# Expert weights split into 16-bit halves ahead of time, and expert tiles in 16-bit halves with a deeper gather ring

## The chip, the cores and the metric

The kernel runs on one core of one Trainium2 chip. The metric is the device time of one execution in microseconds, from the median of several runs. Besides these runs there is one profiled execution, whose trace is used for all durations below. Engines are named as in the trace: PE is TensorE (PEld its weight loads), DVE is VectorE, ACT is ScalarE, POOL is GpSimd, and SP is the engine that issues most DMAs.

## The reference, cut to what matters

The input is an image of 64 x 64 = 4096 tokens with 512 channels. A block of attention with four heads and relative positions is added to it; then each token is normalised, its channel 0 picks one of eight bins, and the token is multiplied by the 512 x 512 matrix of its bin. That product is added to the token.

```
y = x[..., INDEX]
mem = jnp.sum(y[..., None] > BINS, axis=-1)
for k in range(N_BINS):
    sel = (memf == k)[:, None].astype(x.dtype)
    out = out + sel * (xf @ W[k])
...
x = x + _L0_conv_ref(_ln_c(x), L0_conv_w_qkv, L0_conv_rel_height, L0_conv_rel_width)
t = _to_tokens(x)
t = t + _L0_ffn_ref(_ln_t(t), L0_ffn_W)
```

## The kernel before, in words

The kernel has three stages, one block of code each, and all engines meet at a barrier between two of them.

**project** normalises eight blocks (`tb`) of 512 tokens and makes q, k and v. Each block has twelve outputs (`idx` 0 to 11). For each, PE runs `product` (twelve matmuls: four chunks of 128 channels, each in three parts of a product of split numbers, in `split_product`), ACT writes the high half (`high`) and DVE the low half (`low`) of the result, and SP stores both. Behind outputs 1 to 4 PE also makes the products with the relative positions (`relative`). Behind output 3 DVE takes the statistics of the next block, behind output 6 it normalises it (`normalise`: five small operations and four that write `p_xn`), and behind outputs 7 to 10 PE turns the four parts of the next block (`turn`); the first `turn` waits for the first part of `p_xn`. POOL does one thing here: it subtracts the high from the whole weights for k and v, at the start. The eight blocks are three passes of a loop of two, and two written out.

**attend** is the attention, written out in full. Its last steps are an addition of the input by DVE (`a_o_out`), statistics, and a store of the sum by SP (`store_out`). SP waits at its end until every store has landed (`stored`), and so holds the barrier.

**bin_experts** has a chain that ends in row numbers, and a loop over tiles. DVE makes one long chain of small operations that counts tokens per bin and gives each token a place; `f_in_tile`, `f_number_in_tile` (by POOL) and `f_in_lane` are tables of zeros, ones and numbers, and 32 matmuls into `f_slot_ps` turn them into lists of rows, one column per tile. Meanwhile SP loads the eight expert matrices into `f_w_rest`, ACT copies their high parts into `f_w_hi`, and `low_w` subtracts, three times on POOL and five times on DVE. Then there are 40 tiles of 128 tokens. For each, POOL gathers 128 rows of h1 by an indirect DMA (`gather`), DVE normalises (`f_xf`), PE turns (`f_turn`), ACT and DVE write high and low halves (`f_xfhi`, `f_xflo`, fp32r), PE makes twelve matmuls (`f_bank`), DVE adds the input (`f_res`) and POOL scatters the rows (`scatter`). The order on each engine is that of the code. The gather of tile j+3 (`RING` is 4) is issued when the result of tile j-1 is done. PE's `one` turns tile j+1 before it multiplies tile j, and the product waits until the weights of its bin are ready:

```
bin_no = pe.value_load(tile_bin[0:1, bass.ds(j, 1)], min_val=0, max_val=BINS - 1)
pe.wait_ge(w_lo_done, bin_no + 1)
pe.wait_ge(lo_done, j + 1)
```

## Time and profile before

| | |
|---|---|
| median of 3 runs | 2064.02 us (2058.85 to 2070.46) |
| the profiled execution, its time | 2063.11 us |
| its span, from the first to the last instruction | 2061.3 us |
| mean granted TensorE clock | 0.979 of full |
| busy: PE, DVE, ACT, POOL | 92%, 78%, 72%, 53% of the span |
| project | to about 361 us |
| attend | about 364 to 1859 us |
| bin_experts | 1861.9 us to the end |

How to read it: shares of busy time are averages over stages that differ. The three stages follow one another with a barrier in between, so each is read for itself: what is gained in one is gained in the whole, unless the time at its end is set by something else. Matmuls are pipelined; what one of them costs is the distance from its start to the start of the next, not its duration.

### The profile page before, as it was taken

The page shows a single profiled execution, that of the slowest core. Times are in us where ns is not written, and L with a number is a line of the kernel's source. Part 1 is how long each engine was busy: PE and PEld are TensorE (multiplying, and loading weights), DVE is VectorE, ACT ScalarE, POOL GpSimd, SP SyncE. Part 2 cuts the span into 40 slices and gives each one's busy share as a digit, 9 for nine tenths or more (in the row PEclk, how much of TensorE's full clock was granted, in tenths as well). Part 3 has the DMA queues.
Part 4 walks back from the last instruction along what each step waited for, and adds up shares of the span by engine and source line. Part 5 has one row for each costly group of instructions (what it writes and reads, how often), then busy time and mean ns, then how long its engine had stood idle before and what let it go on. Part 6 is the DMA issues. An engine that isn't in the chain of part 4 may idle for free. (4 is left out here: it accounts for less than half of the span.)

```text
span 2061.3 us, 37590 instructions
## 1 busy us (share of the span) xinstructions
PE 1903.4 (92%) x12708; PEld 1353.1 (66%) x12709; DVE 1612.0 (78%) x2737; ACT 1483.7 (72%) x2084; POOL 1091.7 (53%) x675
## 2 busy tenths in 40 slices
PE   4999999799999989999998999999899999981997
PEld 3777777366666655666665566666566666661776
DVE  5443442799999978999998899999889999977664
ACT  3333333698999978989998799999889999973111
POOL 1000000866666655766666566666566666624454
PEclk9999999899999999999999999999999999995999
DMA  4445545899999999999999999999999999996343
GB/s 154 151 137 160 166 148 164 177 181 192 188 187 188 192 213 187 191 182 194 187 187 218 200 184 185 189 189 191 211 211 187 186 187 190 188 169 189 112 144 97
DMA packets 1090341, 368.70 MB, mean 179 GB/s; under 512 B 979070, under 2 KB 1069694, under 8 KB 1090176
## 3 DMA queue, kind: packets, MB, share of 16 engines
q1 hardware_dynamic: 1083776, 347.65, 85.5%
q0 software_dynamic: 6400, 18.92, 2.9%
q8 instruction: 94, 1.54, 0.3%
q14 instruction: 71, 0.58, 0.1%
HBM read 72.84 MB, written 60.85 MB: 65 GB/s over the span
## 5 line engine op out<-in xcount | busy, mean ns | idle before, releaser
L713 POOL TENSOR_TENSOR a_pos<-bias_by_column,bias_by_row 128x1024 f32<-128x1024 f32 x512 | 973.0, 1901 | 812.0 <-DVE a_tops L884 453.0
L900 DVE SCALAR_TENSOR_TENSOR a_r<-a_pair,a_r 128x1024 f16<-128x1024 f32 x512 | 624.5, 1220 | 94.2 <-ACT a_r L842 86.6
L884 DVE CUSTOM_DVE_ANT_0 a_rows<-a_pair,a_pos 128x1024 f32<-128x1024 f32 x512 | 624.9, 1220 | 49.7 <-PE a_pair L69 32.9
L832 ACT ACTIVATE a_pair<-a_rows,a_neg_top,scales 128x1024 f32<-128x1024 f32 x512 | 619.4, 1210 | 46.0 <-DVE a_tops L884 45.6
L842 ACT ACTIVATE a_r<-a_pair 128x1024 f16<-128x1024 f32 x512 | 522.6, 1021 | 49.3 <-issue 23.1
L67 PE MATMUL a_o<-a_p,a_v 128*128 128x256 f16 x1792 | 489.1, 273 | 35.7 <-DMA a_p<-a_r 35.6
L69 PE MATMUL a_o<-a_p,a_v 128*128 128x256 f16 x1792 | 489.3, 273 | 0.0
L68 PE MATMUL a_o<-a_p,a_v 128*128 128x256 f16 x1792 | 489.3, 273 | 0.0
L67 PE MATMUL a_pair<-k,q 128*128 128x512 f16 x1024 | 391.3, 382 | 27.9 <-DVE a_r L900 11.2
L68 PE MATMUL a_pair<-k,q 128*128 128x512 f16 x1024 | 391.1, 382 | 0.0
L69 PE MATMUL a_pair<-k,q 128*128 128x512 f16 x1024 | 390.9, 382 | 0.0
L67 PEld LDWEIGHTS a_o<-a_p,a_v 128*128 128x128 f16 x1792 | 175.4, 98 | 79.6 <-issue 42.6
L436 DVE SCALAR_TENSOR_TENSOR p_out<-p_bank,scales,p_out 128x512 f16<-128x512 f32 x96 | 72.0, 750 | 193.8 <-ACT p_out L359 193.8
L359 ACT ACTIVATE p_out<-p_bank,scales 128x512 f16<-128x512 f32 x96 | 66.0, 688 | 186.9 <-PE p_bank L69 186.9
L68 PEld LDWEIGHTS a_o<-a_p,a_v 128*128 128x128 f16 x1792 | 175.4, 98 | 37.3
L852 ACT ACTIVATE a_p_tail<-a_turn 128x512 f16<-128x512 f16 x256 | 152.0, 594 | 63.5 <-PE a_turn L787 52.4
L69 PEld LDWEIGHTS a_o<-a_p,a_v 128*128 128x128 f16 x1792 | 175.6, 98 | 20.6
L69 PEld LDWEIGHTS a_pair<-k,q 128*128 128x128 f16 x1024 | 100.8, 98 | 122.8 <-issue 3.5
L67 PEld LDWEIGHTS a_pair<-k,q 128*128 128x128 f16 x1024 | 100.6, 98 | 106.1 <-issue 16.1
L68 PEld LDWEIGHTS a_pair<-k,q 128*128 128x128 f16 x1024 | 100.8, 98 | 67.8 <-issue 1.9
L787 PEld LDWEIGHTS a_turn<-a_ident_half,a_r 128*128 128x128 f16 x1024 | 79.1, 98 | 64.2 <-DVE a_r L900 3.8
L1173 ACT ACTIVATE f_xfhi<-f_turn 128x512 fp32r<-128x512 f32 x40 | 24.0, 599 | 124.1 <-PE f_turn L1131 124.1
(154 smaller groups left out, 2371.3 us busy)
## 6 DMA issues: line engine op xcount, KB each, us to landing
rel_products<-p_rel SPq DMA_DIRECT2D x32, 512.0 KB, 3.1
p_x<-x_t SPq DMA_DIRECT2D x8, 1024.0 KB, 5.8
q_halves<-p_out SPq DMA_DIRECT2D x32, 256.0 KB, 2.6
k_halves<-p_out SPq DMA_DIRECT2D x32, 256.0 KB, 2.6
v_halves<-p_out SPq DMA_DIRECT2D x32, 256.0 KB, 2.3
q<-q_halves SPq DMA_DIRECT2D x32, 256.0 KB, 3.9
k<-k_halves SPq DMA_DIRECT2D x16, 512.0 KB, 5.1
a_v<-v_halves SPq DMA_DIRECT2D x16, 512.0 KB, 5.0
```

Of the source, the lines that this page charges most:

```text
L67: pe.matmul(out, w_lo, m_hi, start=first, stop=False)
L68: pe.matmul(out, w_hi, m_lo, start=False, stop=False)
L69: return pe.matmul(out, w_hi, m_hi, start=False, stop=last)
L359: act.activation(half_of(idx, 0), whole_of(idx), ACT.Copy, scale=scale_of(idx)).then_inc(hi_done, 1)
L436: dve.scalar_tensor_tensor(out=half_of(idx, 1), in0=whole_of(idx), scalar=scale_of(idx), in1=half_of(idx, 0), op0=ALU.mult, op1=ALU.subtra ...
L713: pool.tensor_tensor(pos[c][:, :].rearrange("p (x y) -> p x y", y=SIDE), lw[own][:, k, :].unsqueeze(1).to_broadcast([P, CH // SIDE, SIDE]) ...
L787: mm = pe.transpose(tail_ps[:, k * P:(k + 1) * P], r_both[c + i][:, BY_DMA, half, :], ident_half[:, :])
L832: act.activation(weights_of(like, s)[:, :], rows[s][:, :], ACT.Exp, bias=neg_top[:, t:t + 1], scale=scales[:, TRUE_LOGITS:TRUE_LOGITS + 1] ...
L842: act.activation(r_both[c][:, :, 0, :], weights_of(like, s)[:, :].rearrange("p (j k) -> p j k", k=P), ACT.Copy, scale=2.0 ** P_UP).then_in ...
L852: act.activation(p_tail[like % 2][:, c:c + 2, :, own].rearrange("p c s q -> p (c s) q"), tail_ps[:, :].rearrange("p (x q) -> p x q", q=P), ...
L884: dve.tensor_tensor_reduce(rows[s][:, :], score_of(like, s)[:, :], pos[c][:, :], 1.0, -3.0e38, ALU.add, ALU.max, tops[:, t, c:c + 1]) \
L900: dve.scalar_tensor_tensor(out=r_both[c][:, :, 1, :], in0=weights_of(like, s)[:, :].rearrange("p (j k) -> p j k", k=P), scalar=2.0 ** P_UP ...
```

## The change

- In **project** POOL loads the eight expert matrices in 32 pieces of 128 x 512, twice. After the first load DVE takes each piece's largest absolute value (`see_piece`), behind one output each, from block 0, output 4 on, through block 2. In block 3 a common power of two comes from these (`largest_bin`, `spread_bin`, `scale_bins`, two more transposes on PE). After the second load ACT writes the scaled high half of each piece in float16 (`high_piece`) and DVE the low half (`low_piece`), from block 4, outputs 3 and 4 on, through block 6. POOL stores both halves in `w_halves` in HBM. POOL's DMAs are all issued from its own queue. The loop over blocks is written out.
- At the end of **attend** SP no longer waits for the stores. POOL waits for them in bin_experts, ahead of its first gather.
- In **bin_experts** the weights come as halves, one DMA of 128 x 8 KB per matrix: two right after the store of the norms, six after the second gather has landed. SP itself counts `w_ready` up, behind all eight issues. `low_w` and the copies by ACT are gone. The tables for the row numbers are float16, `f_number_in_tile` has two parts, one by DVE and one by ACT, and `f_in_lane` is made in two parts of 16 columns. The tiles' halves are float16, scaled by 2^11, and the result is scaled back. `RING` is 8 instead of 4, so rows are gathered seven tiles ahead. The 40 tiles are written out.

```diff
@@ project, POOL
+                def load_piece(unit):
+                    if unit >= BUFS + PIECES:
+                        pool.wait_ge(bin_lo_done, unit - BUFS - PIECES + 1)
+                    elif unit >= BUFS:
+                        pool.wait_ge(bin_seen, unit - BUFS + 1)
+                    k, c = divmod(unit % PIECES, CC)
+                    pool.dma_start(piece(unit), w_bins[k, c * P:(c + 1) * P, :]).then_inc(bin_loaded[unit % BUFS], 16)
+                def store_piece(i):
+                    k, c = divmod(i, CC)
+                    pool.wait_ge(bin_lo_done, i + 1)
+                    pool.dma_start(w_dram[k, :, c * 2 * C:(c + 1) * 2 * C], w_out[i % OUT_BUFS][:, :, :].rearrange("p s n -> p (s n)")) \
+                        .then_inc(bin_stored[i % OUT_BUFS], 16)
+                pool.wait_ge(w_lo_done, 1)
+                pool.wait_ge(w_lo_rest_done, 2)
+                pool.wait_ge(largest_done, 4)
+                for unit in range(PIECES):
+                    load_piece(unit)
+                for i in range(PIECES + STORE_LAG):
+                    if i < PIECES:
+                        load_piece(PIECES + i)
+                    if i >= STORE_LAG:
+                        store_piece(i - STORE_LAG)
@@ project, ACT and DVE
+                    act.activation(w_out[i % OUT_BUFS][:, 0, :], piece(unit), ACT.Copy, scale=w_scale[:, 0:1]).then_inc(bin_hi_done, 1)
...
+                def see_piece(unit):
+                    dve.wait_ge(bin_loaded[unit % BUFS], 16 * (unit // BUFS + 1))
+                    dve.tensor_reduce(w_seen_by[:, unit:unit + 1], piece(unit), AX.X, ALU.max, apply_absolute_value=True) \
+                       .then_inc(bin_seen, 1)
+                def low_piece(i):
+                    dve.wait_ge(bin_hi_done, i + 1)
+                    dve.scalar_tensor_tensor(out=w_out[i % OUT_BUFS][:, 1, :], in0=piece(PIECES + i), scalar=w_scale[:, 0:1],
+                                             in1=w_out[i % OUT_BUFS][:, 0, :], op0=ALU.mult, op1=ALU.subtract) \
+                       .then_inc(bin_lo_done, 1)
@@ attend, SP
-                sp.wait_ge(stored, GROUPS * 16)
@@ bin_experts
-    RING = 4
+    RING = 8
+    FIRST_BINS = 2
-        w_hi = sb("f_w_hi", [P, BINS, CC, C], F32R)
-        w_rest = sb("f_w_rest", [P, BINS, CC, C])
+        w = sb("f_w", [P, BINS, CC, 2, C], F16)
-        xf_hi = [sb(f"f_xfhi{i}", [P, CC, P], F32R) for i in range(2)]
-        xf_lo = [sb(f"f_xflo{i}", [P, CC, P], F32R) for i in range(2)]
+        xf_hi = [sb(f"f_xfhi{i}", [P, CC, P], F16) for i in range(2)]
+        xf_lo = [sb(f"f_xflo{i}", [P, CC, P], F16) for i in range(2)]
@@ bin_experts, SP
+                sp.wait_ge(route_step, NORMED)
+                sp.dma_start(h1_dram[:, C:].rearrange("(t p) c -> p t c", p=P), norm[:, :, :]).then_inc(norm_stored, 16)
                 for k in range(BINS):
+                    if k == FIRST_BINS:
+                        sp.wait_ge(gathered[1], 16)
+                    sp.dma_start(w[:, k, :, :, :].rearrange("p c s n -> p (c s n)"), w_dram[k]).then_inc(w_loaded[k], 16)
+                for k in range(BINS):
+                    sp.wait_ge(w_loaded[k], 16)
+                    sp.sem_inc(w_ready, 1)
@@ bin_experts, POOL
-                for k in range(EARLY):
-                    low_w(pool, k, w_lo_done)
-
-                pool.wait_ge(route_step, PLACED + 1)
-                pool.tensor_tensor(number_in_tile[:, :, :], in_tile[:, :, :],
-                                   numbers.unsqueeze(2).to_broadcast([P, JT, TILES]), ALU.mult).then_inc(numbered, 1)
+                pool.wait_ge(h1_stored, 16 * GROUPS)
...
-                low_w(pool, BINS - 1, last_w_done)
@@ bin_experts, PE
-                    pe.wait_ge(w_lo_done, bin_no + 1)
+                    pe.wait_ge(w_ready, bin_no + 1)
```

Three places show what this moves. DVE in project, block 0, before: behind the low half of output 6 (`p_out2`) come the small operations of `normalise` that end in `p_xn`, the tile that PE turns (register operations between the rows are left out).

```order
L436 SCALAR_TENSOR_TENSOR p_out2<-p_bank2,scales,p_out2 128x512
...
L413 RECIPROCAL p_rstd<-p_dev 128x4
...
L415 TENSOR_TENSOR p_newton<-p_rstd 128x4
...
L417 SCALAR_TENSOR_TENSOR p_newton<-p_mv,p_newton 128x4
...
L420 TENSOR_SCALAR p_newton<-p_newton 128x4
```

The same place on DVE now:

```order
L507 SCALAR_TENSOR_TENSOR p_out1<-p_bank1,scales,p_out1 128x512
L512 TENSOR_REDUCE p_w_seen_by<-p_w_raw0 128x1
L507 SCALAR_TENSOR_TENSOR p_out2<-p_bank2,scales,p_out2 128x512
L512 TENSOR_REDUCE p_w_seen_by<-p_w_raw0 128x1
L484 RECIPROCAL p_rstd<-p_dev 128x4
L486 TENSOR_TENSOR p_newton<-p_rstd 128x4
L488 SCALAR_TENSOR_TENSOR p_newton<-p_mv,p_newton 128x4
```

One reduction of a piece now stands between each low half and what follows it, and so one between output 6 and `normalise`.

POOL in bin_experts before, from its setting of constants to its first scatter, `f_h` being the gathered rows:

```order
L1086 MEMSET f_above 128x32
L1087 MEMSET f_above 128x32
L1052 TENSOR_TENSOR f_w_rest<-f_w_rest,f_w_hi 128x2048 x2
L1092 TENSOR_TENSOR f_number_in_tile<-f_in_tile,f_steps 128x1280
L1099 DMA f_h<-h,f_from 128x514 x3
L1052 TENSOR_TENSOR f_w_rest<-f_w_rest,f_w_hi 128x2048
L1099 DMA f_h<-h,f_from 128x514 x2
L1104 DMA out<-f_res,f_to 4096x512
```

And now:

```order
L1191 MEMSET f_above 128x32
L1192 MEMSET f_above 128x32
L1199 DMA f_h<-h,f_from 128x514 [waits f_from_done,h1_stored,f_norm_stored]
L1199 DMA f_h<-h,f_from 128x514 [waits f_from_done] x7
L1199 DMA f_h<-h,f_from 128x514 [waits f_res_done,f_from_done]
L1204 DMA out<-f_res,f_to 4096x512
```

POOL's four operations on tensors are gone from here, and eight gathers stand ahead of the first that waits for a result.

SP at the end of attend and in bin_experts before:

```order
L648 DMA h<-a_o_out 128x4x128 [waits a_o_done]
L625 UNCONDITIONAL_BRANCH [waits a_stored]
L1067 UNCONDITIONAL_BRANCH [waits barrier_Pool_Activation_PE_DVE_SP_release]
L1069 DMA f_steps<-steps 128x239
L1070 DMA f_tri_raw<-tri 128x256
L1072 DMA f_w_rest<-w_bins 128x4x512 x3
L1077 DMA h<-f_norm 128x32x2 [waits f_route_step]
L1072 DMA f_w_rest<-w_bins 128x4x512 x5
```

And now:

```order
L762 DMA h<-h_out 128x4x128 [waits a_o_done]
L739 UNCONDITIONAL_BRANCH
L1171 UNCONDITIONAL_BRANCH [waits barrier_Pool_Activation_PE_DVE_SP_release]
L1173 DMA f_steps<-steps 128x240
L1174 DMA f_tri_raw<-tri 128x256
L1176 DMA h<-f_norm 128x32x2 [waits f_route_step]
L1180 DMA f_w<-w_halves 128x4096 x2
L1180 DMA f_w<-w_halves 128x4096 [waits f_gathered1]
L1180 DMA f_w<-w_halves 128x4096 x5
L1169 UNCONDITIONAL_BRANCH [waits f_w_loaded0,f_w_loaded1,f_w_loaded2,f_w_loaded3,f_w_loaded4,f_w_loaded5,f_w_loaded6,f_w_loaded7]
```

The wait for the stores is gone, the store of the norms stands ahead of all weights, and six of the eight loads of weights stand behind the second gather.

## Rows read from the trace of the kernel before

**Rows 1.** All waits of PE from 31 to 360 us: total us, times, longest.

```profile
PE p_turn L288 <- DVE p_xn L425: 2.1, 7, 0.3
```

**Rows 2.** Groups to 330 us: count | busy us, mean ns | idle before, releaser.

```profile
L436 DVE SCALAR_TENSOR_TENSOR p_out<-p_bank,scales,p_out 128x512 f16<-128x512 f32 x86 | 64.5, 749 | 168.1 <-ACT p_out L359 168.1
...
L455 DVE TENSOR_REDUCE p_largest<-p_w_raw 128x1 f32<-128x2048 f32 x3 | 6.7, 2278 | 0.0
```

**Rows 3.** Timeline where attend ends: start us, us; DMAs on h to landing.

```profile
1858.13 0.37 SPq L648 DMA_DIRECT2D h<-a_o_out  x1
...
DMA to landing us min/median/max: 3.2/4.3/16.2
...
1858.25 0.49 DVE L931 BATCH_NORM_STATS2 h_stats<-a_o_out 128x6 f32<-128x128 f32 x2
...
1861.92 0.35 SPq L1069 DMA_DIRECT2D f_steps<-steps  x1
```

**Rows 4.** Timeline of DVE, 1870 to 1889 us.

```profile
1870.84 4.79 DVE L1240 TENSOR_TENSOR f_ends<-f_ends 128x8 f32<-128x8 f32 x3
1875.67 4.43 DVE L1245 TENSOR_SCALAR f_starts<-f_ends 128x8 f32<-128x8 f32 x1
...
1882.81 1.49 DVE L1267 TENSOR_TENSOR f_in_tile<-f_tile_f,f_steps 128x1280 f32<-128x1280 f32 x1
1884.22 4.42 DVE L1270 TENSOR_TENSOR f_in_lane<-f_lane_f,f_steps 128x4096 fp32r<-128x4096 f32 x1
```

**Rows 5.** Timeline of POOL, 1871 to 1904 us.

```profile
1871.10 8.96 POOL L1052 TENSOR_TENSOR f_w_rest<-f_w_rest,f_w_hi 128x2048 fp32r<-128x2048 f32 x2 [8.38 <-ACT f_w_hi L1185]
...
1900.87 0.95 POOL L1099 DMA_INDIRECT f_h<-h,f_from  x1 [0.30 <-issue]
1902.13 0.95 POOL L1099 DMA_INDIRECT f_h<-h,f_from  x1 [0.30 <-issue]
1903.10 4.50 POOL L1052 TENSOR_TENSOR f_w_rest<-f_w_rest,f_w_hi 128x2048 fp32r<-128x2048 f32 x1
```

**Rows 6.** Timelines of PE and DVE up to the first product.

```profile
1890.98 6.99 PE L1161 MATMUL f_slot_ps<-f_number_in_tile,f_in_lane 128*128 128x40 f32 x32 [23.85 <-POOL f_number_in_tile L1092]
...
1903.13 5.22 DVE L1298 TENSOR_SCALAR f_xf<-f_h 128x512 f32<-128x512 f32 x2 [4.51 <-DMA f_h<-h,f_from]
...
1908.04 1.94 PE L1131 MATMUL f_turn<-identity,f_xf 128*128 128x128 f32 x8 [10.07 <-DVE f_xf L1298]
1910.74 0.79 PE L67 MATMUL f_bank<-f_w_hi,f_xflo 128*128 x1 [0.76 <-DVE f_xflo L1303]
```

**Rows 7.** First matmuls of tiles 1, 4, 5 and 38 on PE.

```profile
1915.96 0.48 PE L67 MATMUL f_bank<-f_w_hi,f_xflo 128*128 x1
...
1928.39 0.48 PE L67 MATMUL f_bank<-f_w_hi,f_xflo 128*128 x1
...
1931.62 0.48 PE L67 MATMUL f_bank<-f_w_hi,f_xflo 128*128 x1
...
2044.70 0.50 PE L67 MATMUL f_bank<-f_w_hi,f_xflo 128*128 x1
```

**Rows 8.** Three matmuls from start to start: fp32r in a tile, f16 in attend.

```profile
1963.00 0.39 PE L67 MATMUL f_bank<-f_w_hi,f_xflo 128*128 x1
...
1963.70 0.40 PE L67 MATMUL f_bank<-f_w_hi,f_xflo 128*128 x1
...
603.62 0.38 PE L67 MATMUL a_pair<-k,q 128*128 128x512 f16 x1
...
604.27 0.38 PE L67 MATMUL a_pair<-k,q 128*128 128x512 f16 x1
```

**Rows 9.** SP's issues of the loads of weights.

```profile
1862.80 1.53 SPq L1072 DMA_DIRECT2D f_w_rest<-w_bins  x3
...
1865.82 17.70 SPq L1072 DMA_DIRECT2D f_w_rest<-w_bins  x5
```

**Rows 10.** Idle time of DVE ahead of users of the gathered rows: us, times.

```profile
DMA f_h<-h,f_from: 13.1, 21
```

More of the change, by code:

```diff
@@ L102, in project @@
     NORM = 2 * TPB + 5 + TPB
+    PIECES = BINS * CC
+    BUFS = 3 * CC
+    OUT_BUFS = 8
+    STORE_LAG = 4
+    slots = [(tb, idx) for tb in range(NB) for idx in range(OUTS)]
+    SEEN_AT = {at: i for i, at in enumerate(slots[4:4 + PIECES])}
+    SCALED_IN = 3
+    HIGH_AT = {at: i for i, at in enumerate(slots[4 * OUTS + 3:4 * OUTS + 3 + PIECES])}
+    LOW_AT = {at: i for i, at in enumerate(slots[4 * OUTS + 4:4 * OUTS + 4 + PIECES])}
+    assert max(SEEN_AT) < (SCALED_IN, 0) and max(LOW_AT) < (NB - 1, 0)
     with ExitStack() as ctx:
@@ L129, in project @@
         rel = [sb(f"p_rel{i}", [P, TPB, REL]) for i in range(2)]
+        w_seen_by = sb("p_w_seen_by", [P, PIECES])
+        w_out = [sb(f"p_w_out{i}", [P, 2, C], F16) for i in range(OUT_BUFS)]
+        w_power = sb("p_w_power", [P, 1])
+        w_inverse = sb("p_w_inverse", [P, 1])
         largest = sb("p_largest", [P, P])
@@ L168, in project @@
         rel_stored = [sem(f"p_rel_stored{i}") for i in range(2)]
+        bin_loaded = [sem(f"p_bin_loaded{i}") for i in range(BUFS)]
+        bin_seen = sem("p_bin_seen")
+        bin_hi_done = sem("p_bin_hi_done")
+        bin_lo_done = sem("p_bin_lo_done")
+        bin_stored = [sem(f"p_bin_stored{i}") for i in range(OUT_BUFS)]
+        w_largest_done = sem("p_w_largest_done")
+        w_scale_step = sem("p_w_scale_step")
+        w_scale_done = sem("p_w_scale_done")
         def half_of(idx, s):
@@ L178, in whole_of, with piece @@
             return own if idx < 2 * HEADS else own.rearrange("p (h d) -> p h d", h=HEADS)
+        def piece(unit):
+            i = unit % BUFS
+            return w_raw[i // CC][:, i % CC, :]
         def scale_of(idx):
@@ L185, in all_blocks @@
             def all_blocks(eng, one):
-                with eng.Fori(0, NB // 2 - 1) as m:
-                    one(m * 2, 0, True, True)
-                    one(m * 2 + 1, 1, True, True)
-                one(NB - 2, 0, True, False)
-                one(NB - 1, 1, False, False)
+                for tb in range(NB):
+                    one(tb, tb % 2, tb < NB - 1, tb < NB - 2)
             @block.sync
@@ L270, in _ @@
                     sp.wait_ge(rel_stored[i], 16 * (NB * HEADS // 2 + 1))
+                for i in range(OUT_BUFS):
+                    sp.wait_ge(bin_stored[i], 16 * (PIECES // OUT_BUFS))
             @block.gpsimd
@@ L954, in _, with bin_experts @@
                 all_blocks(dve, one)
-def bin_experts(nc, sem, h1_dram, stats, first, mv, w_bins, steps_in, tri_in, ident, out):
-    RING = 4
+def bin_experts(nc, sem, h1_dram, h1_stored, stats, first, mv, w_dram, w_scale, steps_in, tri_in, ident, out):
+    RING = 8
+    FIRST_BINS = 2
     assert TILES % RING == 0
-    EARLY = 2
+    GROUPS = HEADS * NB
+    PARTS = 2
     with ExitStack() as ctx:
@@ L1047, in bin_experts @@
         scattered = [sem(f"f_scattered{i}") for i in range(RING)]
[L1049 to L1053 removed]
         def all_tiles(eng, one):
[L1057 removed]
+            for j in range(TILES):
                 one(j, j % RING)
[L1059 to L1063 removed]
         with nc.Block() as block:
@@ L1182, in _ @@
                 act.activation(tri[:, :], tri_raw[:, :], ACT.Copy).then_inc(tri_done, 1)
-                for k in range(BINS):
-                    act.wait_ge(w_loaded[k], 16)
-                    act.activation(w_hi[:, k, :, :], w_rest[:, k, :, :], ACT.Copy).then_inc(w_hi_done, 1)
+                for half, whole in ((lane_numbers_half, lane_numbers), (tile_numbers_half, tile_numbers), (rows_up_half, rows_up)):
+                    act.activation(half[:, :], whole, ACT.Copy).then_inc(halved, 1)
+                act.wait_ge(route_step, PLACED + 1)
+                act.activation(number_in_tile[:, :, 1, :], in_tile[:, :, :], ACT.Copy, scale=row_in).then_inc(numbered, 1)
                 all_tiles(act, high)
@@ L1324, in one @@
                         normalise(j + 2, (i + 2) % RING)
-                    if not before and j == 0:
-                        for k in range(EARLY + 2, BINS - 1):
-                            low_w(dve, k, w_lo_done)
-                        dve.wait_ge(last_w_done, 1)
-                        dve.sem_inc(w_lo_done, 1)
-                dve.wait_ge(slots_done, 2)
+                dve.wait_ge(slots_done, 3)
                 for j in range(RING - 1):
@@ L1373, in metaformer_block @@
             ahead = (k_sb, q_sb, lw, lh, k_loaded, q_loaded, bias_loaded)
-            project(nc, sem, x_t, w_qkv_t, rel_t, ident_in, ident, scales, q_dram, k_dram, v_dram, rel_dram, *ahead)
-            attend(nc, sem, q_dram, k_dram, v_dram, rel_dram, x_t, h1_dram, stats, first, mv, ident, scales, *ahead)
-        bin_experts(nc, sem, h1_dram, stats, first, mv, w_bins, steps, tri, ident, out)
+            project(nc, sem, x_t, w_qkv_t, rel_t, ident_in, ident, scales, q_dram, k_dram, v_dram, rel_dram,
+                    w_bins, w_dram, w_scale, *ahead)
+            attend(nc, sem, q_dram, k_dram, v_dram, rel_dram, x_t, h1_dram, stats, first, mv, ident, scales,
+                   o_out, h1_stored, *ahead)
+        bin_experts(nc, sem, h1_dram, h1_stored, stats, first, mv, w_dram, w_scale, steps, tri, ident, out)
 def kernel(x, L0_conv_w_qkv, L0_conv_rel_height, L0_conv_rel_width, L0_ffn_W):
```

152 lines of the change are left out of this document (100 added, 52 removed).

## Prediction

> **What bounds the kernel now.** I read three stages apart. In project I asked first what PE waits for: in 330 us it waits 2.1 us in all, seven times 0.3 us, each time for DVE's normalised tile ahead of the first turn of a block [rows 1]. So PE sets this stage, and DVE has room everywhere but at that place. Attend is not touched but for its last wait. In bin_experts I read the timelines. Its chain of small operations on DVE holds four on 8 columns that last 4.79 us (three) and 4.43 us (one) [rows 4], while POOL subtracts weights from 1871.10 to 1880.06 [rows 5]. The first product starts at 1910.74 [rows 6], 49 us after the stage began at 1861.92 [rows 3]. After it, tile 1 starts at 1915.96 and tile 38 at 2044.70, which is 128.74 us for 37 tiles or 3.48 us each; undisturbed neighbours stand 3.23 us apart (1928.39, 1931.62) [rows 7]. The difference is mostly the gather: DVE stood 13.1 us idle, 21 times, for gathered rows [rows 10], and a late tile delays PE's turn.
>
> **Project: a cost.** 32 reductions and 32 low halves are added on DVE, 32 high halves on ACT, 96 DMAs on POOL. A reduction of 2048 columns takes 2278 ns [rows 2], so one of 512 takes 0.57 us; a low half of 512 columns takes 0.75 us [rows 2]. ACT's copies are of the same size and stand where it is idle. These hide behind PE, whose outputs are at least twelve matmuls or 2.8 us apart (0.70 us for three [rows 8]) and 3.43 us on average (329 us for 96 [rows 1]), except the one that stands between output 6 and `normalise`: there DVE is already 0.3 us late [rows 1], so it is added in full. That is blocks 0, 1 and 2 with 0.57 each and blocks 4, 5 and 6 with 0.75 each: 3.96 us. If the cover at the other outputs were gone, all 64 would cost 42 us, but nothing else waits there. The two transposes on PE cost 0.24 us each at half clock (1.94 us for 8) [rows 6], and I take 0.6 for the two with their waits. Sum +4.6 us, bounds 0 and +8. For POOL's direct DMAs there is no row; its indirect ones start 1.26 us apart [rows 5]. In the second pass a load and a store per output are 2.5 us, below the spacing of outputs, and the loads run four outputs ahead. The first pass has outputs 0 to 4 of block 0, over 11 us, to land its first piece, and then one piece per output against 1.26 us. So I take nothing for them, with the rival below. The loop written out costs nothing: PE shows no wait at its ends [rows 1].
>
> **The barrier: a gain.** The last store of h is issued at 1858.13 and lands no sooner than 3.2 us later, at 1861.33; the next stage starts at 1861.92, so the barrier itself takes 0.6 us. Other work ends with DVE at 1858.74 [rows 3]. With SP's wait gone the stage starts at 1859.35: 2.5 us. POOL's wait for the stores in its place is covered by over 20 us of routing.
>
> **Routing: a gain.** POOL has nothing on tensors here any more. The four operations on 8 columns end at 1880.10, 9.26 us after their start [rows 4]; by the nearest rows one costs 0.25 us (two statistics in 0.49 [rows 3]), so together 1.0: 8.2 us gained, 7.3 were they twice as long. Behind them, `f_in_tile` starts at 1882.81 and takes 1.49, `f_in_lane` starts at 1884.22 and takes 4.42 [rows 4]. Before, PE's 32 matmuls start when POOL's table is ready, at 1890.98, and end 6.99 us later, at 1897.97 [rows 6]. Now, on the same clock of the trace, DVE makes its part of the number table from 1884.2 until 1885.7 (1.49), half of `f_in_lane` until 1887.9 and the rest until 1890.1. ACT's part runs beside it. PE does 16 matmuls from 1887.9 on and 16 from 1890.1 on. One costs 0.218 us now (6.99 / 32); with 16-bit weights I take 0.15, between that and the 0.11 that half of an f16 matmul of 512 columns takes (0.65 us for three [rows 8]). The last ends at 1890.1 + 2.4 = 1892.5 instead of 1897.97: 5.4 us gained, bounds 4.3 and 6.1. One more small operation on DVE behind them takes back 0.3.
>
> Here a rule of the Trainium skill is weighed. The row shows about one element per 1.08 ns for a table with a repeated operand (4.42 us for 4096) [rows 4], in fp32; these tables are float16 now. By the Trainium skill's "Vector Engine (DVE) Microarchitecture Reference", section 5.1, a two-source operation on 16-bit data runs at double rate only with inner steps of one, and one with an operand read again and again (step 0) ran at single rate. By that rule the tables cost what they cost before, which is what the sum has; at double rate they would end about 3.7 us sooner. No row of this trace shows such a float16 table.
>
> **From the gather to the first product: a gain with a new wait.** Before, the first rows are there at 1903.13 and the product starts at 1910.74, 7.6 us later [rows 6]. The two `f_xf` lasted 5.22 us beside POOL's subtraction of 4.50 us [rows 5, 6]; without it one takes at most 0.75, as the low halves do [rows 2], PE's first turn starts some 0.8 us after the rows, not 4.9, and turn to product is 2.7 us as now. That would be 3.5 us. But now SP waits for the second gather (1.26 us later [rows 5]), then issues six loads and only then counts `w_ready`. Three free issues took 1.53 us [rows 9], so six take 3.1; with two hand-overs of 0.1 the first product starts 4.5 us behind the rows. PE waits there, and behind it every tile. Gain 7.6 - 4.5 = 3.1 us; bounds 4.1 (no wait) and -6 (rival 1). The gathers of tiles 2 to 6 are needed later than the loads slow them, and at the worst pace, 17.70 us for five issues or 3.5 us each [rows 9], a matrix comes as fast as a tile is done, while a bin has several tiles.
>
> **Tiles: the largest gain.** In a tile, three fp32r matmuls take 0.70 us from start to start and three f16 ones 0.65 [rows 8]; twelve save 0.20 us. The turns stay fp32. So the undisturbed tile goes from 3.23 to 3.03 us. With gathers seven tiles ahead nothing comes late: a gather and a scatter cost POOL 2.5 us per tile, below 3.03. DVE has its res, low half, normalise and two casts, at most 3 x 0.75 of the p_out row [rows 2] and 0.3 for the casts, 2.55 us, so PE keeps the pace. 37 tiles: 128.74 - 37 x 3.03 = 16.6 us. Tile 0 runs at the half clock in both, 5.2 us to tile 1 [rows 6, 7]. The last product saves 0.2. Bounds: 3.23 per tile if f16 buys nothing (9.2 us gained), 2.94 if the switch from turns to product also shortens, whose first matmul lasts 0.48 instead of 0.39 [rows 7, 8] (19.9).
>
> **Sum.** +4.6 - 2.5 - 8.2 - 5.4 + 0.3 - 3.1 - 16.6 - 0.2 = -31.1 us. The profiled execution took 2063.1 us (span 2061.3), which gives 2032.0; the median of the runs is 0.9 above it, and I say **2032.5 us**.
>
> **Rivals.**
> 1. SP's issues block. Before, five issues of 1 MB behind one another took 17.70 us, since the queue was full [rows 9]. If six of 1 MB block alike, at 3.5 us instead of 0.5 for each beyond the third, `w_ready` comes 9 us later. For it: that row. Against: there each load was four runs of 2 KB per partition and a store of 4096 tiny runs stood between them; now it is one run of 8 KB. Time 2041.
> 2. The tile stays near 3.3 us, since DVE's chain res, low half, normalise is bound by hand-overs from PE and ACT, not by its 2.55 us. For it: at 3.23 us DVE needed nearly the whole period when gathers were late. Against: most of its idle time is ahead of a product's end. 37 x 0.25 = 9 us: time 2042.
> 3. Slower than before: POOL's issue of pieces is the bound of project. If a piece's load or store costs POOL c and a DVE wait for it sits in front of every low half, the second pass takes 32 x 2c against 32 outputs of 3.43 us on average (a block of 41.1 us / 12). It starts to cost at c = 1.7 and eats the 31 us at c = 2.2; the first pass would need 3.4. At c = 2.3 the time is 2032 + 37 = 2069. Against: 1.26 us for an indirect one [rows 5]. The Trainium skill's "DMA: Bandwidth & Descriptors", section "SWDGE vs HWDGE vs iDMA", says that POOL writes its descriptors into SBUF state that DVE locks it out of in two-port modes, which would lengthen c while DVE normalises; no row of before shows it.
> 4. The change does not do what it says: 16-bit products take as long as fp32r ones. 37 x 0.20 = 7.4 us: time 2040. Against: the two pitches [rows 8].
>
> **How the numbers follow.** Forecast 0.74 (its own range 2025 to 2039); rival 1 0.09; rival 2 0.08; rival 3 0.04; rival 4 0.05. The likeliest one's range comes from the bounds: tiles +7 and -3, project +3.5 and -4.6, slots and tables about 2 either way, not all at one end. 8 in 10 need rivals 1 and 2 in part: **2024 to 2044**. About 0.5% (10 us) is what a measurement of this kernel can tell from no change. Faster by more than that is all but rival 3 and the tail: 0.94; same 0.02; slower 0.04.
>
> **What would show it.** Right: no wait of PE on DVE in project but at the first turns, there 0.9 to 1.0 us in six blocks; bin_experts starting 0.6 us after attend's last work; four short operations on `f_ends` and `f_starts`; the first product waiting for SP; tiles 3.03 us apart from the second to the last. Wrong: PE waits in project for a low half that waits for a piece, an issue of a weight load over 1 us after the second gather, or tiles over 3.1 us apart with DVE busy ahead of each turn.

## The result, and the profile after

The kernel after has a median of 2036.61 us (2034.61 to 2038.6, 4 runs), the kernel before 2063.41 us beside it (2058.85 to 2070.46, 4 runs). The ratio is 0.9868 with a 95% interval of 0.985 to 0.9887: 1.3% faster. The profiled execution took 2034.61 us, its span is 2032.8; before they were 2063.11 and 2061.3. Forecast were 2032.5 us in a range of 2024 to 2044, with 0.94 on faster.

The span fell by 28.5 us. I cut both traces at the same events (the last low half of project, the last statistics of attend, the first instruction of the next stage, DVE's reading of the slots into `f_from_all`, the first normalised rows, the first products of tiles 0, 1 and 38), so that the pieces add up to the whole:

| from, to | before | after | change | forecast |
|---|---|---|---|---|
| start, last low half of project | 360.08 | 365.53 | +5.45 | +4.6 |
| to attend's last statistics | 1498.17 | 1500.64 | +2.5 | 0 |
| to the next stage | 3.71 | 0.80 | -2.9 | -2.5 |
| to the slots | 36.16 | 21.46 | -14.7 | -13.6 |
| to the first rows | 5.01 | 5.47 | +0.5 | +0.3 |
| to the first product | 7.61 | 4.82 | -2.8 | -3.1 |
| to tile 1 | 5.22 | 5.35 | +0.1 | 0 |
| to tile 38 | 128.74 | 112.48 | -16.3 | -16.6 |
| to the end | 16.6 | 16.25 | -0.4 | -0.2 |

**Project.** All waits of PE from 31 to 366 us (total, times, longest). The first row answers to [rows 1]; the second is at the start of project in both kernels.

```profile
PE p_turn L340 <- DVE p_xn L496: 5.4, 7, 0.9
PE p_relps L396 <- DVE p_spread L578: 4.5, 1, 4.5
PE p_relps L68 <- ACT p_rel L426: 0.8, 1, 0.8
```

The wait for the normalised tile went from 2.1 to 5.4 us, as the forecast had it. The third row is new. It comes from ACT, which waited 5.5 us, four times, for the store of `p_rel` to land before it wrote the buffer again. These stores land later than before, beside the new traffic on POOL's queue: count, KB each, median us to landing; after first, before second.

```profile
p_w_raw<-w_bins POOLq DMA_DIRECT2D x64, 256.0 KB, 4.4
rel_products<-p_rel SPq DMA_DIRECT2D x32, 512.0 KB, 5.0
```

```profile
rel_products<-p_rel SPq DMA_DIRECT2D x32, 512.0 KB, 3.1
```

The groups of the added work in the same window (DVE, then POOL; busy us, mean ns of one, idle before) answer to [rows 2]:

```profile
L517 DVE SCALAR_TENSOR_TENSOR p_w_out<-p_w_raw,w_scale,p_w_out 128x512 f16<-128x512 f32 x32 | 23.8, 744 | 0.0
L512 DVE TENSOR_REDUCE p_w_seen_by<-p_w_raw 128x1 f32<-128x512 f32 x32 | 21.6, 676 | 0.0
...
L314 POOL DMA_DIRECT2D p_w_raw<-w_bins x64 | 35.2, 558 | 87.9 <-DVE p_w_seen_by L512 87.3 <-issue 0.7
L319 POOL DMA_DIRECT2D w_halves<-p_w_out x32 | 17.4, 544 | 158.1 <-DVE p_w_out L517 158.1
```

DVE never idles ahead of its pieces, so they always lie ready, and POOL pays 0.55 us for one of these DMAs. Both of its long waits are for DVE to use up a piece, that is, for free buffers.

**The barrier and the chain.** Timeline after, from attend's last statistics to the first product; the rows answer to [rows 3], [rows 4] and [rows 6].

```profile
1866.17 0.49 DVE L1043 BATCH_NORM_STATS2 h_stats<-h_out 128x6 f32<-128x128 f32 x2
1866.97 0.63 DVE L635 BATCH_NORM_AGGREGATE h_mv<-h_stats 128x2 f32<-128x24 f32 x4 [0.32 <-PEq L739]
...
1876.18 0.57 DVE L1342 TENSOR_TENSOR f_ends<-f_ends 128x8 f32<-128x8 f32 x3
1876.78 0.17 DVE L1347 TENSOR_SCALAR f_starts<-f_ends 128x8 f32<-128x8 f32 x1
...
1879.66 1.49 DVE L1370 TENSOR_TENSOR f_in_tile<-f_tile_f,f_tile_numbers 128x1280 f16<-128x1280 f16 x1
...
1882.60 4.49 DVE L1378 TENSOR_TENSOR f_in_lane<-f_lane_f,f_lane_numbers 128x2048 f16<-128x2048 f16 x2
...
1885.03 1.23 PE L1261 MATMUL f_slot_ps<-f_number_in_tile,f_in_lane 128*128 128x80 f16 x16 [12.56 <-DVE f_in_lane L1378]
1887.14 1.25 PE L1261 MATMUL f_slot_ps<-f_number_in_tile,f_in_lane 128*128 128x80 f16 x16 [0.89 <-DVE f_in_lane L1378]
...
1893.90 0.55 DVE L1406 TENSOR_SCALAR f_xf<-f_h 128x512 f32<-128x512 f32 x1 [4.26 <-DMA f_h<-h,f_from]
...
1895.20 3.32 SPq L1180 DMA_DIRECT2D f_w<-w_halves  x6
...
1898.72 0.61 PE L68 MATMUL f_bank<-f_w,f_xflo 128*128 x1 [1.68 <-SPq L1183]
```

Four operations that took 9.22 us take 0.74. The tables take as long in float16 as in fp32. The last two rows show the new wait: SP issues its six loads in 3.32 us and only then counts, and PE stands 1.68 us for that count.

**Tiles.** First matmuls of tiles 1 and 38 on PE, which answer to [rows 7]: 37 tiles in 112.48 us, 3.04 each. From 1898 to 2016 us DVE has no wait for `f_h` any more [rows 10].

```profile
1904.07 0.38 PE L68 MATMUL f_bank<-f_w,f_xflo 128*128 x1
...
2016.55 0.38 PE L68 MATMUL f_bank<-f_w,f_xflo 128*128 x1
```

### The profile page after: what moved, and what is told of

Same layout as the page of the kernel before. It is cut to its first block and busy times, and to the rows that moved or that the text cites. A ratio compares the mean times of both kernels' runs of the same rounds, so it can differ in the third digit from the quotient of the medians.

```text
span 2032.8 us, 36801 instructions
## 1 busy us (share of the span) xinstructions
PE 1888.8 (93%) x12710; PEld 1309.2 (64%) x12710; DVE 1628.7 (80%) x2807; ACT 1490.7 (73%) x2112; POOL 1123.7 (55%) x767
## 5 line engine op out<-in xcount | busy, mean ns | idle before, releaser
L1274 ACT ACTIVATE f_xfhi<-f_turn 128x512 f16<-128x512 f32 x40 | 23.9, 597 | 110.9 <-PE f_turn L1230 110.9
```

## The experiments

The runs of one kernel spread over 2 to 12 us (0.1 to 0.6%), which is more than most of the single terms. So each verdict rests on the stretch of the profile that the edit touches, and the time stands beside it. The experiments were timed in three later sets, in which the kernel before took 2060.2, 2060.5 and 2060.6 us and not 2063.4. A median of theirs is therefore compared with the kernel after by way of the ratio to the kernel before of the same set; for the kernel after that is 0.9868 (0.985 to 0.9887). Two kernels are the ones of before and after again, for a second profile.

### What the tiles owe to what: a_ring4 and b_ring6

```
-    RING = 8
+    RING = 4
```

> The kernel after with RING = 4: gathers three tiles ahead instead of seven, four buffers of rows and of results; the tiles stay written out and all products stay in 16 bits. Theory (the tile's gain is 0.20 us of shorter products and some 0.25 us of gathers that no longer come late): the first product of tile 38 comes some 8 to 10 us later than in the kernel after, an average of 3.2 to 3.3 us per tile instead of 3.04, with DVE's normalise waiting for the gather in many tiles; time about 2045. Rival (the look ahead is worth nothing, since the loop that was written out or the 16-bit products alone gave the regular tiles): 3.03 to 3.05 us per tile, time unchanged at 2036.

Measured: 2046.62 us (2045.24 to 2050.29); ratio to the kernel before 0.9939 (0.9923 to 0.9956), about 15 us above the kernel after. Tile 38 came 128.86 us after tile 1 (1898.32 to 2027.18), 16.4 us later than in the kernel after, where 8 to 10 were expected. Of it, 7.5 us is one stall at tiles 3 and 4, which I had not foreseen (below). The first matmuls of tiles 4 and 38, and DVE's wait from 1914 to 2025 us:

```profile
1914.88 0.38 PE L68 MATMUL f_bank<-f_w,f_xflo 128*128 x1
...
2027.18 0.39 PE L68 MATMUL f_bank<-f_w,f_xflo 128*128 x1 [0.36 <-DVE f_res L1424]
```

```profile
DVE f_xf L1406 <- DMA f_h<-h,f_from: 10.2, 21, 1.2
```

That is 34 tiles in 112.30 us, 3.30 each, with 10.2 us of waits for `f_h`. Apart from the stall the theory holds with its size, 0.27 us per tile. The rival falls.

In the kernel before:

```
-    RING = 4
+    RING, OUT_RING = 6, 4
...
-            for j in range(2 * RING):
-                one(j, j % RING)
-            with eng.Fori(2, TILES // RING - 1) as m:
...
+            for j in range(TILES):
+                one(j, j % RING)
```

> The kernel before with the rows gathered five tiles ahead instead of three (six buffers of rows; the results keep four) and the tile loop written out for all 40 tiles; everything else as before. Theory: the average from the first product of tile 1 to that of tile 38 falls from 3.48 us to the undisturbed 3.23, which is 9 us, and the kernel from 2063 to about 2054. Rival (late gathers come from something else, such as the queue's own pace, and the 16-bit products alone make the regular tile): still 3.4 to 3.5 us per tile and no change.

Measured: 2055.42 us (2049.13 to 2057.68, 10 runs) against 2060.17 (13 runs), ratio 0.9971 (0.9961 to 0.9981). First matmuls of tiles 3 and 38 on PE:

```profile
1925.49 0.48 PE L67 MATMUL f_bank<-f_w_hi,f_xflo 128*128 x1
...
2037.65 0.48 PE L67 MATMUL f_bank<-f_w_hi,f_xflo 128*128 x1
```

That is 35 tiles at 3.20 us, where the kernel before has 3.42 (1925.16 to 2044.70): 7.4 us gained, and no wait of DVE for `f_h`. But tiles 1 to 3 took 13.0 us instead of 9.2, since POOL's last subtraction and the start of DVE's three now stand behind five gathers, not three. So tile 38 came only 3.6 us sooner after tile 1 (125.13 against 128.74 us), where the expectation had 9. For the same reason the first product came 3.39 us behind the first rows instead of 7.61: the subtraction no longer ran beside the first `f_xf`. So the look ahead gives 0.2 to 0.3 us per tile, with either kind of product. The 16-bit products give 3.20 - 3.03 = 0.17 us where no gather is late, and 3.42 - 3.30 = 0.12 with only three ahead. These are the two halves of the forecast's largest term. The loop was written out in this kernel as well; `a_ring4`, also written out, shows that this alone doesn't make the tiles regular.

### The stall at tile 3: a_ring4_loads_first

POOL and DVE of `a_ring4` in its timeline:

```profile
1899.84 0.95 POOL L1199 DMA_INDIRECT f_h<-h,f_from  x1 [6.75 <-DVE f_res L1424]
...
1907.97 0.55 DVE L1406 TENSOR_SCALAR f_xf<-f_h 128x512 f32<-128x512 f32 x1 [5.10 <-DMA f_h<-h,f_from]
```

The same stretch in windows (length; PE, PEld, DVE, ACT and POOL busy; granted clock, DMA share, GB/s):

```profile
1898.00:1903.00 5.00, 5.00 (x29) 2.76 (x28) 3.47 (x7) 1.19 (x2) 2.09 (x3) 1.00 1.01 425
1903.00:1908.00 5.00, 1.10 (x6) 0.29 (x3) 0.03 (x1) 0.00 (x0) 1.88 (x2) 0.94 1.00 387
1908.00:1913.00 5.00, 4.43 (x13) 2.08 (x14) 2.66 (x8) 0.60 (x1) 2.25 (x2) 0.50 0.59 211
```

The gather of tile 4 was issued at 1899.84, while the six loads of weights kept all DMA engines full, and its rows came at 1907.97, 8.1 us later; later in the loop the median is 3.4. PE's turn of tile 4 stands ahead of its product of tile 3, so that product waited. And PE, which had stood still for 4.5 us, went on at a granted clock of 0.50, its 1.2 GHz level, for a tile.

```
                 for k in range(BINS):
-                    if k == FIRST_BINS:
-                        sp.wait_ge(gathered[1], 16)
```

> The kernel after with RING = 4 as in a_ring4, and SP issues the loads of all eight bins at once instead of holding six back until the second gather has landed. In a_ring4 the product of tile 3 came 8.2 us and that of tile 4 5.4 us after the one ahead, DVE waiting 5.1 us for a gather that was issued while the DMA engines were full with the six loads. Theory (those loads are in that gather's way): the stall goes from tile 3, which now comes within 4 us of tile 2, and the wait for the first gathered rows gets longer instead, from 4.4 us to between 6 and 12, since the loads now run across it; the average per tile from tile 4 on stays near 3.3 us. Rival (the fourth gather is late for another reason, such as its wait for the first result, which both kernels have): tile 3 comes 8 us after tile 2 here too, and the first rows land as in a_ring4.

Measured: 2042.56 us (2037.98 to 2045.21), ratio 0.9911. Tile 3 came 3.68 us after tile 2. The first rows took their share of the delay instead:

```profile
1896.14 0.55 DVE L1404 TENSOR_SCALAR f_xf<-f_h 128x512 f32<-128x512 f32 x1 [8.53 <-DMA f_h<-h,f_from]
```

From tile 4 on a tile takes 3.30 us (1913.41 to 2025.44 for 34). All three numbers of the theory came. The loads delay whichever gather runs beside them; seven gathers ahead carry the kernel after across this (there, of the 15 gathers up to 1925 us the slowest landed after 10.2 us, and no tile from the third on waited for its rows).

### The wait at the barrier: a_stored

```
+                sp.wait_ge(stored, GROUPS * 16)
```

> The kernel after, with SP waiting for the last stores of h1 at the end of attend again, ahead of the barrier. Theory: the gap between DVE's last instruction of attend and its first of bin_experts goes from 0.77 us back to about 3.7, all else moves by as much: +2.5 to +2.9 us, time about 2039.4. Rival (the wait only moves to the gather, which needs the stores in any case, so the path was never shortened): 0. The length of attend, 2.5 us longer in the kernel after although none of its instructions changed, is read here too: if it is variation from run to run, it moves by 1 to 3 us here as well; if the change made it, it stays within 0.5 us of the kernel after.

Measured: 2033.56 us (2029.9 to 2038.29), not the expected 2039.4; the ratio of 0.9878 (0.9857 to 0.9899) is 2 us above that of the kernel after, and the two intervals overlap. The stretch itself:

```profile
1859.76 0.48 DVE L1045 BATCH_NORM_STATS2 h_stats<-h_out 128x6 f32<-128x128 f32 x2
...
1863.43 0.63 DVE L635 BATCH_NORM_AGGREGATE h_mv<-h_stats 128x2 f32<-128x24 f32 x4 [3.19 <-PEq L739]
```

3.67 us instead of 0.80: the wait costs 2.87 us where it stands, as the theory has it. The times cannot tell so little: in this profile alone, attend was 4.7 us shorter (1495.93) than in that of the kernel after.

### POOL beside DVE: a_pool_beside and a_copy_beside

```
+                pool.wait_ge(route_step, 14)
+                for i in range(2):
+                    pool.tensor_tensor(idle_out[i][:, :], idle_in[:, :], idle_in[:, :], ALU.subtract)
```

> The kernel after, with extra work: one memset and two subtractions of 128x2048 on POOL in buffers that nothing else reads, the subtractions begun while DVE has its chain of small operations on eight columns. No instruction waits for their result; only POOL's own stores of later steps could stand behind them. Theory (in the kernel before, POOL's subtractions beside the chain made DVE's small operations 1.6 to 4.4 us long instead of under 0.6): those that fall beside the two subtractions get as long again, the stretch from the start of bin_experts to the slots grows by 6 to 9 us, time about 2044. Rival (the small operations were long in the kernel before for another reason, such as what they wait for, or the type of their operands): the stretch stays at 21.5 us, time unchanged at 2036.

Measured: 2042.36 us (2036.74 to 2047.09), ratio 0.9904. The stage's start to the slots took 27.23 us instead of 21.46, 5.8 more, just under the expected 6 to 9. POOL, then DVE:

```profile
1880.28 7.51 POOL L1200 TENSOR_TENSOR f_idle_out<-f_idle_in 128x2048 f32<-128x2048 f32 x2 [5.13 <-DVE f_upto L1336]
...
1880.62 3.71 DVE L1342 TENSOR_TENSOR f_filled<-f_upto,f_steps 128x256 f32<-128x256 f32 x1
1884.36 0.42 DVE L1346 TENSOR_REDUCE f_ends<-f_filled 128x8 f32<-128x256 f32 x1
1884.82 3.40 DVE L1350 TENSOR_TENSOR f_ends<-f_ends 128x8 f32<-128x8 f32 x3
1888.25 0.17 DVE L1355 TENSOR_SCALAR f_starts<-f_ends 128x8 f32<-128x8 f32 x1
```

Each subtraction of POOL (3.75 us) holds one DVE instruction until it ends, whatever that instruction's size, and the reduction between them isn't held. So the cost is the rest of POOL's instruction. What forecast and expectation called "small operations that stretch" are held ones: in the kernel before, the third `f_ends` and then `f_starts` each sat out one subtraction of 4.48 us [rows 4, 5]. In its second profile, where POOL began 0.8 us earlier against the chain, the first and the second `f_ends` did. Which instruction is held is a matter of where POOL stands. A closer look at DVE in the trace of before:

```profile
1871.25 4.38 DVE L1240 TENSOR_TENSOR f_ends<-f_ends 128x8 f32<-128x8 f32 x1
```

And the kernel with copies:


```
-                    pool.tensor_tensor(idle_out[i][:, :], idle_in[:, :], idle_in[:, :], ALU.subtract)
+                    pool.tensor_copy(idle_out[i][:, :], idle_in[:, :])
```

> The kernel a_pool_beside with two copies of 128x2048 on POOL (one operand each) in place of its two subtractions of the same size (two operands), begun at the same place beside DVE's chain; again extra work that nothing reads. In a_pool_beside one instruction of DVE was stretched to the end of each subtraction (3.71 us instead of 0.43, and three in 3.40 instead of 0.57), and the reduction between them was not. Theory (it is POOL's two-operand instruction that holds DVE's next one with operands in SBUF): copies hold nothing, the start of the stage to the slots takes 21.1 to 21.5 us as in the kernel after. Rival (any long POOL instruction does it): two DVE instructions end with the copies again and the stretch takes 24 to 28 us.

Measured: 2036.17 us (2035.48 to 2039.87), ratio 0.9888; the stretch took 23.81 us, just under the rival's 24 to 28. My theory falls: copies hold DVE too, only they are shorter.

```profile
1873.31 4.10 POOL L1200 COPY f_idle_out<-f_idle_in 128x2048 f32<-128x2048 f32 x2 [5.11 <-DVE f_upto L1336]
...
1873.67 2.00 DVE L1342 TENSOR_TENSOR f_filled<-f_upto,f_steps 128x256 f32<-128x256 f32 x1
1875.70 0.42 DVE L1346 TENSOR_REDUCE f_ends<-f_filled 128x8 f32<-128x256 f32 x1
1876.15 1.68 DVE L1350 TENSOR_TENSOR f_ends<-f_ends 128x8 f32<-128x8 f32 x3
```

Again `f_filled` ends with the first copy (half of 4.10 us, at 1875.36; `f_filled` 0.3 us later) and the first `f_ends` with the second (1877.41). The Trainium skill's "SBUF — State Buffer", section "Who interferes with whom", says that a DVE instruction with two inputs in SBUF contends with a POOL instruction that reads SBUF, that the later one waits for the whole of the earlier, and that a reduction on this chip never contends. These two traces agree in all three points (3.71 and 2.00 us against 0.43 alone; 0.42 for the reduction in both). That a POOL instruction which only writes holds nothing was not tried. A `TENSOR_SCALAR`, which has one tensor as input, is held too: in the kernel before `f_starts` [rows 4], and the first `f_xf`, which took 4.76 of the 5.22 us [rows 6]. And it works the other way round:

```profile
1884.38 6.46 POOL L1092 TENSOR_TENSOR f_number_in_tile<-f_in_tile,f_steps 128x1280 fp32r<-128x1280 f32 x1 [4.32 <-DVE f_in_tile L1267]
```

This POOL table of before began 0.16 us after DVE's `f_in_lane`, which ended at 1888.64 [rows 4], and ended 2.2 us after that. At the pace of the subtractions in `a_pool_beside` (3.75 us for 2048 columns), 1280 columns are an estimated 2.3 us. So POOL stood some 4 us behind DVE, and PE behind POOL [rows 6].

### What is left to gain: a_ready_early, a_normalise_first, best

```
+                        for first_k in range(FIRST_BINS):
+                            sp.wait_ge(w_loaded[first_k], 16)
+                            sp.sem_inc(w_ready, 1)
                         sp.wait_ge(gathered[1], 16)
```

> The kernel after, but SP counts w_ready for the first two bins as soon as these have landed, ahead of its wait for the second gather and of its six issues of weight loads. Theory: in the kernel after PE waits 1.68 us at its first product for that count alone; without it the product follows DVE's low half, so the time from the first rows (DVE's first f_xf) to the first product falls from 4.8 to 3.1 us, and nothing later takes it back: -1.7 us. Rival: PE then waits for something else that ends at the same time (low half, turn), less than 0.5 us gained. The median cannot tell 1.7 us; the stretch in the profile can.

Measured: 2029.77 us (2026.55 to 2031.43). From DVE's first `f_xf` (1892.73) to the first product (1896.11) it took 3.38 us instead of 4.82: 1.4 us, and PE's wait on SP is gone. The theory holds, 0.3 us short in this pair. In the seven profiles where PE waits for the count, this stretch took 4.8 to 5.8 us, 5.3 on average, so the edit is worth 1.9 on average. Tile 1 then came 4.30 us after the first product instead of 5.35, since the matmuls of tile 0 went from 0.43 to 0.22 us apart after the seventh, and not only at the tile's end. The ratio, 0.9849 (0.9834 to 0.9864), is 4 us below that of the kernel after, with intervals that overlap.

```
                         if more and idx == HEADS + 2:
                             normalise(tb + 1, 1 - p)
+                        if (tb, idx) in SEEN_AT:
+                            see_piece(SEEN_AT[tb, idx])
+                        if (tb, idx) in LOW_AT:
+                            low_piece(LOW_AT[tb, idx])
```

> The kernel after, but in project DVE takes its piece (of the maximum or of a low half) behind the normalise of the next block's tile in the same iteration, not ahead of it. Theory: PE's waits for p_xn at the first turns, 5.4 us in seven, go back to the 2.1 us in seven of the kernel before, and project ends 3.3 us sooner (last low half on DVE at 360.2 to 362.2 us instead of 363.1 to 365.5 in the four profiles with the piece ahead). Rival (the piece delays DVE's whole chain wherever it stands): PE waits as long at another place, such as for a low half or a result, and project ends within 0.5 us of where it did.

Measured: 2030.46 us (2023.52 to 2034.62). PE's waits in project:

```profile
PE p_relps L396 <- DVE p_spread L578: 4.5, 1, 4.5
PE p_relps L68 <- ACT p_rel L426: 2.6, 2, 2.4
PE p_turn L340 <- DVE p_xn L496: 1.6, 7, 0.2
```

The wait at the first turns fell by 3.8 us, below the kernel before. Yet project ended at 363.43 us, no sooner than the earliest of the kernels with the piece ahead (363.10): the wait behind `p_rel` was 2.6 us, where it was 0 to 1.0 in the eight profiles with the piece ahead. So the theory is right on the place and wrong on the worth. Against the mean of those eight profiles, 364.3, project ended 0.8 us sooner here and 2.0 in `best` (362.25), not 3.3; the rest comes back, most of it as the wait behind `p_rel` (1.7 us in `best`). The expectation missed its 360.2 to 362.2 both times. The ratio is 0.9846 (0.9827 to 0.9865).

> The kernel after with the count of the first two bins ahead of the wait (as in a_ready_early), DVE's pieces behind normalise (as in a_normalise_first), and the in_lane comparison in four parts instead of two, so that PE's matmuls for the slots start sooner and only the last quarter of them stands behind DVE. Theory: -1.7 us, -3.3 us and -0.5 us: the median about 5.5 us below that of the kernel after, near 2031. Rival (each of them only uncovers the next wait): within 1.5 us of the kernel after.

The third part is one line:

```
-    PARTS = 2
+    PARTS = 4
```

Measured: 2028.03 us (2026.68 to 2028.91, 5 runs), ratio to the kernel before 0.9844 (0.9831 to 0.9858). Start of the stage to the slots: 21.00 us instead of 21.46; first rows to first product 3.38. But 0.36 of the 21.46 is a wait for `f_tri_raw` that the second profile of the kernel after doesn't have, and in the six other profiles with two parts and nothing added to the stretch (that one among them) it is 21.1 to 21.3 us. So four parts give 0.1 to 0.3 us, not 0.5. In the profile the three edits give that, 1.4 to 1.9 and some 2 us, about 4 together, under the 5.5 expected; the ratio is 5 us below that of the kernel after, and the two intervals overlap. It has the lowest median here, by an amount that these runs do not fix.

### Attend, whose instructions nobody changed: before_again, after_again

> The kernel before, unchanged, for a second profile. Theory (attend's length varies from one execution to the next, in kernels whose instructions there are the same: 1495.9 to 1507.1 us in eight profiles of kernels that keep the change, 1498.2 and 1498.8 in two that don't): a second profile of the same kernel differs from 1498.2 by 1 us or more. Rival: it lies within 0.5 us, and the spread belongs to the kernels. Project, which is steady: last low half at 360 to 361 us.

> The kernel after, unchanged, for a second profile. Theory as for the kernel before: attend differs from 1500.6 us by 1 us or more, in either direction, so that the 2.5 us by which attend was longer after the change is no effect of it. Rival: it lies within 0.5 us. The tiles, which are steady: 3.03 to 3.05 us each from tile 1 to tile 38; project's last low half between 363 and 366 us.

Measured: `before_again` took 2063.84 us with attend at 1498.56 (+0.4), project at 361.07; `after_again` 2031.01 us with attend at 1496.99 (-3.65), project at 365.50, its tiles at 3.04. For the kernel after, the theory holds: one kernel differs from itself by more than the +2.5 us of the table. For the kernel before, the theory asked for 1 us or more and the rival for less than 0.5: 0.4 us is the rival's. Over all profiles, attend took 1495.9 to 1507.1 us in ten with the change (mean 1500.4) and 1498.2 to 1498.8 in three without (mean 1498.5). So the variation itself is wider with the change, as far as three profiles can tell. PE's wait for the DMAs of `a_p` goes roughly along: 31.3 us in `a_stored`, the shortest, 35.6 in the kernel before, 40.4 in `a_pool_beside`, the longest. Whether the change adds something under 2 us there, or only makes attend less steady, is open.

## Why the prediction was right, and where it was off

**Project (+4.6; +5.45 in this pair).** The mechanism is the one forecast: a piece ahead of `normalise` delays the first turn. `a_normalise_first` shows the place. Measured waits are 0.8 to 0.9 us in six blocks, 3.3 us more in all. The sum was 3.96 since it let the whole piece count. The reduction was mis-sized: 676 ns, not 570. I scaled [rows 2] in proportion to the columns, but by 2278 ns for 2048 and 676 for 512 one costs 0.14 us plus 1.04 ns per column. The two transposes, 0.6 us in the sum, cost about 0.2: the outputs around each of them take 0.1 us longer than in the other blocks. Not foreseen at all was that `p_rel`'s stores land later: in 4.5 to 5.0 us in the ten profiles with the change, in 3.1 in the three without, which lets PE wait 0 to 1.0 us with the piece ahead. That the new DMA traffic does it is a reading; no run takes the traffic away alone. Over the profiles, project ends at 360.7 us without the change (three) and at 364.3 with it (eight with the piece ahead): +3.6, so the sum was 1.0 too high. In this pair 0.8 us comes from the first output of project, which took 4.44 us in the profile of before, but 5.28 in its second profile and 5.27 after.

**Barrier (-2.5; -2.9).** Right, and `a_stored` puts 2.87 us on that one wait.

**Routing (-13.6 to the slots; -14.7).** The start of the stage to `f_in_tile` fell from 20.85 us to 12.69, -8.2 as forecast, with 0.36 us lost to a wait for `f_tri_raw` that is not in every profile. Why is shown by `a_pool_beside`: DVE's instructions were held, not slow. From `f_in_tile` to the end of the matmuls it fell from 15.16 to 8.73 us, -6.4 where the sum had 5.4 and an upper bound of 6.1. The mis-sized term is the matmul: 16 take 1.23 us, 0.077 each, not 0.15. My lower end took half of a matmul of 512 columns, and this one has 80. `f_in_lane` kept its time in float16 (4.49 us for both halves against 4.42), so this trace agrees with what the Trainium skill's "Vector Engine (DVE) Microarchitecture Reference", section 5.1, says of a two-source operation on 16-bit data whose innermost step is 0, that is, one element read again and again. The page has a whole row read again and again at double rate; the prediction's words do not tell the two apart.

**First rows to first product (-3.1; -2.8).** Right with its new wait: PE stood 1.68 us for SP's count. `a_ready_early` removes it and gains 1.4. The 3.5 us without the wait was right too: 3.4 in `b_ring6` and the three kernels after in which PE doesn't wait. Rival 1 is out at its size, 3.5 us for an issue: the six took 3.32 us here and 3.2 to 4.2 in the nine profiles with this order. But single issues lasted over 1 us in seven of the nine, up to 1.62, which the prediction had named as a sign of being wrong. So the six were put too low at 3.1, and the first product came 5.3 us behind the rows on average, not 4.5; the usual gain is 2.3 us. What holds an issue no run shows; that the queue was full is only the prediction's reading of [rows 9].

**Tiles (-16.6; -16.3).** Right in both halves, as `a_ring4` and `b_ring6` show, with 0.12 to 0.17 us for the products where the sum had 0.20, and 0.22 to 0.27 for the look ahead. Rival 4 is out (3.20 against 3.03 us with nothing late), and so is rival 2: every tile but a few stands 3.02 to 3.05 us apart. The sentence that the gathers of tiles 2 to 6 "are needed later than the loads slow them" bore more than it seemed: with three ahead it would have cost 7.5 us once.

**Rival 3** is out by far: POOL's direct DMAs cost 0.55 us, where 1.7 would have begun to cost.

The profile came out 2.6 us above the summed 2032.0, as much as attend's variation. That the sum is so close is in part luck: in this pair project cost 0.9 us more and the routing gained 1.1 more than forecast, and the median of the kernel after lies 2.0 us above its profiled execution, not 0.9.

## What to carry to other kernels

Price a gather by what else the DMA engines carry while it runs: 3.4 us in an even loop became 8 to 10 beside six loads of 1 MB, and only the distance ahead covers that. A long POOL instruction that reads SBUF, begun beside a chain of small DVE ones, costs the chain the rest of its own length, even where the held one has eight columns; take POOL's arithmetic out of the chain's time, or give DVE a reduction there. Where the order in a loop is free, put added work behind the step whose result the bounding engine waits for, and expect the next wait to take back part of the gain. Compare medians of different sets through the kernel before that was timed beside each.

## What the runs showed of the hardware that I had not expected

- A DVE instruction of 128x8 lasted until a POOL instruction ended that had begun ahead of it, 4.38 us where it takes 0.19. A copy on POOL does this as a subtraction does (2.05 and 3.75 us for 128x2048). A reduction on DVE is not held.
- With few columns, float16 saves far more than with many. The slot matmuls follow each other at 0.077 us with 80 columns of float16, and at 0.218 with 40 of fp32r, both at 0.50 of the clock. In these windows (columns as above; before first) PEld was busy for 0.21 us per weight load before, nearly all the time, so there the weight loads set the pace; after it was 0.07. What sets the 0.077 is open: 80 columns at the pace of a 512-column float16 product, 0.43 us at this clock, are an estimated 0.07 too. With 512 columns in a tile the step to float16 saves 0.016 us each [rows 8].

```profile
1891.00:1898.00 7.00, 6.97 (x32) 6.85 (x32) 5.17 (x5) 4.74 (x3) 0.00 (x0) 0.50 0.52 190
```

```profile
1885.00:1889.00 4.00, 2.48 (x32) 2.14 (x32) 3.58 (x7) 0.00 (x0) 0.00 (x0) 0.50 0.00 0
```

- With 25 MB more moved in project (75.5 instead of 50.2 MB from 31 us on), stores in another queue landed in 5.0 us, not 3.1.
- After 4.5 us without work, in the middle of the tiles, PE's granted clock was 0.50, its 1.2 GHz level, for the tile after.
